# Another deal of query blocks over four cores, with the opening, the late query rows and the K-stage loads rearranged

### What does this kernel compute?

```python
# x: (2, 8192, 2048); 16 heads of 128
xn = layernorm(x)
q, k, v = xn @ Wq + bq, xn @ Wk + bk, xn @ Wv + bv
w = softmax(q @ k.T / sqrt(128) + causal_mask)      # per head
attn = (w @ v) @ Wo + bo
sc = xn @ Wr.T                                       # 32 experts
g = softmax(sc) * top2_mask(sc); g = g / (g.sum(-1) + 1e-8)
ffn = einsum('bts,btsr,srh->bth', g, einsum('bth,shr->btsr', xn, U), V)
ffn = ffn * (0.9 + 0.2 * (g @ sigmoid(attr @ Wa)))   # rank 16
out = x + attn + ffn
```

### What was edited?

The deal goes from 28, 16, 12 and 8 owned blocks to 29, 15, 10 and 10. Blocks 0, 1 and 2, which have few keys, all go to place 3. The groups of the attention are now listed by hand; place 3 has four groups in place of three. The first 8 query rows of a place go as before; the others are loaded after the V stage into the second half of the weight buffer W2, normalized there, and transposed by DMA straight into the operand buffer, with no way through memory. The first four rows' normalization and the first eight evictions stand ahead of the branch by place. The store of the first normalized chunk waits for the last piece of the K weights. In the K stage, transposes for the next chunk are issued one quarter of a chunk earlier. Three of the six buffers for attention output lie elsewhere.

```diff
-OWN = [
-    list(range(3, 31)),
-    [2] + list(range(31, 46)),
-    [0, 1] + list(range(46, 56)),
-    list(range(56, 64)),
+GROUPS = [
+    [[3, 4, 5], [6, 7, 8], [9, 10, 11], [12, 13, 14], [15, 16, 17], [18, 19, 20],
+     [21, 22, 23], [24, 25, 26], [27, 28, 29], [30, 31]],
+    [[32, 33, 34], [35, 36, 37], [38, 39, 40], [41, 42, 43], [44, 45, 46]],
+    [[47, 48, 49], [50, 51, 52], [53, 54], [55, 56]],
+    [[0, 57, 58], [1, 59, 60], [2, 61], [62, 63]],
 ]
+OWN = [[b for g in groups for b in g] for groups in GROUPS]
 NBMAX = max(len(o) for o in OWN)
 
 UNITS = 12
 OST = 130
-NOST = 6
+NOST, NOST_R = 6, 3
...
+        self.nv_rows = min(8, self.nb)
         self.lnv = {}
-        for j in range(self.nb):
-            self.lnv.setdefault(j * (self.e - 8) // self.nb, []).append(j)
+        for j in range(self.nv_rows):
+            self.lnv.setdefault(j * (self.e - 8) // self.nv_rows, []).append(j)
...
+        self.qgroups, self.group_of = [], {}
+        for g in GROUPS[self.p]:
+            lo = len(self.group_of)
+            self.qgroups.append(list(range(lo, lo + len(g))))
+            for i in range(lo, lo + len(g)):
+                self.group_of[i] = len(self.qgroups) - 1
...
+        def xd_of(j):
+            return W2[:, 16384 + j % 8 * D: 16384 + (j % 8 + 1) * D]
...
-            xnt_store(0)
+            E.wait_ge(s_x4[3], 16)
             for m in range(8):
                 k_store(m)
                 if m == 1:
+                    E.wait_ge(s_wk[7], 16)
+                    xnt_store(0)
+                if m == 2:
...
-                    if q == 1 and c + 1 < nch:
+                    if q == 0 and c + 1 < nch:
                         transposes(c + 1)
...
+            def xq_transposes(m):
+                E.wait_ge(s_qmm, KT * (m - 1))
+                for j in P.qchunks[m]:
+                    E.wait_ge(s_nrm, P.e + j + 1)
+                    E.dma_start_transpose(
+                        out=xt(m % 2, 4)[:, j % 4], in_=xd_of(j)).then_inc(s_txq[m % 2][j % 4], 16)
...
-                    xq_load(m + 2)
+                    xq_transposes(m + 2)
...
+            if P.nb > 8:
+                E.wait_ge(s_vmm, P.nv)
+            for j in range(8, P.nb):
+                if j >= 16:
+                    m = (j - 8) // 4
+                    E.wait_ge(s_txq[m % 2][j % 4], 16 * (m // 2))
+                E.dma_start(out=xd_of(j), in_=xq[j * 128:(j + 1) * 128, :]).then_inc(s_xd[j % 8], 16)
...
-                E.wait_ge(s_xl[b], 16 * (len([c for c in range(nch) if (nch + c) % 2 == b]) + m // 2 + 1))
+                if m < 2:
+                    E.wait_ge(s_xl[b], 16 * (len([c for c in range(nch) if (nch + c) % 2 == b]) + 1))
+                else:
+                    for k in range(nblk):
+                        E.wait_ge(s_txq[b][k], 16 * (m // 2))
...
+            if P.nb > 8:
+                row_stats(E, P, P.e + 8)
+                for j in range(8, P.nb):
+                    if j + 1 < P.nb:
+                        row_stats(E, P, P.e + j + 1)
+                    row_norm(E, P, P.e + j)
...
+            row_stats(E, places[0], 0)
+            for i in range(4):
+                if i < 3:
+                    row_stats(E, places[0], i + 1)
+                row_norm(E, places[0], i)
...
+                    if c in (4, 7, 10, 13):
+                        j = 4 * (m + 2) + (c - 4) // 3
+                        if j < P.nb:
+                            row_rstd(E, P.e + j)
...
+            row_rstd(E, 0)
+            k_evictions(E, places[0], 0, 8)
```

More of the change, by code:

```diff
@@ L83, in __init__ @@
         self.routes = []
-        base = 0
         for c, blocks in enumerate(self.chunks):
@@ L87, in __init__ @@
             if mine:
-                self.routes.append((c, [b - blocks[0] for b in mine], base))
-                base += len(mine)
+                self.routes.append((c, [b - blocks[0] for b in mine],
+                                    [self.own.index(b) for b in mine]))
+        self.gts = [16 * sum(len(self.routes[i][1]) for i in range(r % 2, r + 1, 2))
+                    for r in range(len(self.routes))]
         self.qchunks = groups_of(list(range(self.nb)), 4)
         self.ochunks = groups_of(list(range(self.nb)), 4)
+        self.nv_rows = min(8, self.nb)
         self.lnv = {}
-        for j in range(self.nb):
-            self.lnv.setdefault(j * (self.e - 8) // self.nb, []).append(j)
+        for j in range(self.nv_rows):
+            self.lnv.setdefault(j * (self.e - 8) // self.nv_rows, []).append(j)
         self._attention()
@@ L98, in _attention @@
     def _attention(self):
-        self.qgroups = groups_of(list(range(self.nb)), 3)
+        self.qgroups, self.group_of = [], {}
[4 more added lines that the diff above has]
+                self.group_of[i] = len(self.qgroups) - 1
         units = []
@@ L176, in _memory @@
                 assert 7 * 2048 + 8192 <= at
-                self.ost_at = [take(768) for _ in range(NOST)]
+                self.ost_at = [take(768) for _ in range(NOST_R)]
         self.pt_at = [take(3072) for _ in range(3)]
@@ L191 @@
 W1_AT = 76032
-R_BYTES = W1_AT + 65536
+R_BYTES = W1_AT + 65536 + 256
 def build_nc():
@@ L247, in build_nc @@
         rc = e(nc.sbuf_tensor("rc", [128, 2 * 4], F32))
-        sc_e = e(nc.sbuf_tensor("sc_e", [128, 4 * S], F32))
-        sc_d = e(nc.sbuf_tensor("sc_d", [128, 4 * S], F32))
-        sc_t = e(nc.sbuf_tensor("sc_t", [128, 4 * S], F32))
+        sc = e(nc.sbuf_tensor("sc", [128, 12 * S], F32))
+        sc_bf = sc.bitcast(BF16)
+        sc_e, sc_d, sc_t = (sc[:, i * 4 * S:(i + 1) * 4 * S] for i in range(3))
         sm = e(nc.sbuf_tensor("sm", [128, 8 * 4], F32))
@@ L293, in build_nc @@
         s_xqs = sem("xq_store")
+        s_xd = [sem(f"xq_load{i}") for i in range(8)]
+        s_txq = [[sem(f"xq_transposed{i}_{k}") for k in range(4)] for i in range(2)]
         s_aw_mm, s_aw_exp, s_aw_v = sem("aw_mm"), sem("aw_exp"), sem("aw_dve")
@@ L355, in o_cols, with ost @@
             return pso[:, j * OST: j * OST + n]
+        def ost(P, g, n):
+            i = g % NOST
+            if i < NOST_R:
+                return rb(P.ost_at[i], n)
+            if i == NOST_R:
+                return wrs[:, 0:n]
+            return sc_bf[:, (i - NOST_R - 1) * 384:(i - NOST_R - 1) * 384 + n]
         def rows_of(ap, b0, nblk):
@@ L457, in v_store @@
                 ).then_inc(s_vst[m % 3], 16)
-            xt_load(1)
             for i in range(3):
@@ L462, in prog_sync @@
             E.dma_start(out=rf(BVB_AT, D), in_=bv_i).then_inc(s_bv, 16)
+            xt_load(1)
             gts = 0
             def gt_store(r):
-                _, mine, base = P.routes[r]
+                _, _, at = P.routes[r]
                 E.wait_ge(s_gtv, r + 1)
-                E.dma_start(out=gt_scr[:, base * 128:(base + len(mine)) * 128],
-                            in_=R[0:S, GT_AT[r % 2] // 2: GT_AT[r % 2] // 2 + len(mine) * 128]
-                            ).then_inc(s_gts[r % 2], 16)
+                for k, ob in enumerate(at):
+                    E.dma_start(out=gt_scr[:, ob * 128:(ob + 1) * 128],
+                                in_=R[0:S, GT_AT[r % 2] // 2 + k * 128: GT_AT[r % 2] // 2 + (k + 1) * 128]
+                                ).then_inc(s_gts[r % 2], 16)
+            def xq_transposes(m):
[4 more added lines that the diff above has]
+                        out=xt(m % 2, 4)[:, j % 4], in_=xd_of(j)).then_inc(s_txq[m % 2][j % 4], 16)
             def xq_load(m):
@@ L474, in xq_load @@
                 b = m % 2
[L475 to L479, removed]
+                E.wait_ge(s_vmm, P.vcount[nch - 2 + m, 3])
+                E.wait_ge(s_rmm, len([1 for rcn, _, _ in P.routes if rcn <= nch - 2 + m]))
                 if m == 0:
-                    E.wait_ge(s_xqs, 16 * P.nb)
+                    E.wait_ge(s_xqs, 16 * P.nv_rows)
                 E.dma_start(out=rb(XT_AT[b], len(blocks) * D).rearrange("p (b f) -> p b f", f=D),
@@ L534, in prog_sync @@
                 if m + 2 < nqc:
-                    xq_load(m + 2)
+                    xq_transposes(m + 2)
             for i in range(2):
                 E.wait_ge(s_qst[i], 16 * len(range(i, nqc, 2)))
-            for i in range(2):
-                E.wait_ge(s_gts[i], 16 * len(range(i, len(P.routes), 2)))
+            for r in range(max(0, len(P.routes) - 2), len(P.routes)):
+                E.wait_ge(s_gts[r % 2], P.gts[r])
             def gate_spread(sx):
@@ L556, in o_store @@
                                                       ].rearrange("(b p) f -> p b f", p=128),
-                    in_=rb(P.ost_at[g % NOST], len(qg) * 128).rearrange("p (b f) -> p b f", f=128),
+                    in_=ost(P, g, len(qg) * 128).rearrange("p (b f) -> p b f", f=128),
                 ).then_inc(s_ost[g % NOST], 16)
@@ L568, in ot_load @@
             def ot_load(dm):
-                last_g = (H - 1) * ngq + P.ochunks[dm][-1] // 3
```

(79 more changed lines are left out.)

### What did one profiled run look like?

The page is one execution under the profiler, slowest core; times in us unless marked ns, Lnnn a source line. Parts: engine busy times, 40 slices in busy tenths (PEclk is TensorE's granted clock), DMA queues, the critical chain, the costliest instruction groups (busy, mean ns, idle before and its releaser), DMA issues.

```text
span 3011.4 us, 51445 instructions; the slowest of 8 cores (2866.1 to 3011.4 us)
## 1 busy us (share of the span) xinstructions
PE 2953.4 (98%) x21884; PEld 1736.6 (58%) x21884; DVE 540.1 (18%) x1028; ACT 1126.1 (37%) x1098; POOL 84.8 (3%) x164
## 2 busy tenths in 40 slices
PE   5999999999999999999999999999999999999999
PEld 3444444444444444444444444488888888888844
DVE  3122222222111222222222221000000000000023
ACT  2222222222221000000000001399999999999900
POOL 1000000000000000000000000000000000000000
PEclk9999999999999999999999999999999999999999
DMA  9797887969974354332323222172242241131363
GB/s 172 149 197 159 164 172 161 175 157 160 176 146 129 100 147 113 86 104 71 94 96 84 92 68 103 76 221 80 90 143 79 80 139 66 66 125 66 68 151 111
DMA packets 287942, 363.99 MB, mean 121 GB/s; under 512 B 174545, under 2 KB 240274, under 8 KB 278738
## 3 DMA queue, kind: packets, MB, share of 16 engines
q1 hardware_dynamic: 260866, 204.14, 26.8%
q0 software_dynamic: 22080, 146.93, 21.6%
q10 hardware_dynamic: 4752, 9.44, 1.0%
HBM read 276.39 MB, written 121.96 MB: 132 GB/s over the span
## 4 chain that ended last, share of the span: by engine, by line
PE 91%; ACT 4%; DMA 3%; SPq 1%; issue 1%; DVE 1%; POOL 0%; another core or an unknown queue 0%; ACTq 0%; DVEq 0%; POOLq 0%
PE psa L774 29%; PE psa L735 21%; PE pso L881 13%; PE psa L857 12%; PE psa L901 4%; ACT rg L1215 4%; PE psa L808 4%; PE psf L735 3%; PE pso L735 3%; DMA w<-xb 2%; PE psa L905 1%; PE psf L841 1%; SPq L373 1%; DMA kt_scr<-rg 1%; DMA rg<-o_scr 0%
## 5 line engine op out<-in xcount | busy, mean ns | idle before, releaser
L1215 ACT ACTIVATE rg<-psa 128x1536 bf16<-128x1536 f32 x646 | 882.0, 1454 | 35.2 <-PE psa L857 31.6
L774 PE MATMUL psa<-w,rg 128*128 128x512 bf16 x4096 | 887.9, 380 | 5.0 <-DVE rg L1026 5.0
L735 PE MATMUL psa<-rg 128*128 128x512 bf16 x3104 | 680.4, 381 | 4.8 <-ACT rg L1153 4.3
L774 PEld LDWEIGHTS psa<-w,rg 128*128 128x128 bf16 x4096 | 401.1, 98 | 489.9 <-issue 9.3
L881 PE MATMUL pso<-rg 128*128 128x129 bf16 x7744 | 558.1, 221 | 3.3 <-DVE rg L1082 2.5
L857 PE MATMUL psa<-rg 128*128 128x128 bf16 (+2 forms) x4400 | 531.5, 260 | 4.7 <-issue 2.3
L735 PEld LDWEIGHTS psa<-rg 128*128 128x128 bf16 x3104 | 304.5, 98 | 374.5 <-issue 12.2
L881 PEld LDWEIGHTS pso<-rg 128*128 128x128 bf16 x7744 | 486.3, 98 | 46.2 <-issue 16.8
L857 PEld LDWEIGHTS psa<-rg 128*128 128x128 bf16 x4400 | 340.8, 98 | 59.7 <-issue 6.2
L1167 ACT ACTIVATE rg<-psa,bks 128x512 bf16<-128x512 f32 x194 | 133.1, 689 | 506.7 <-PE psa L735 471.2
L1026 DVE TENSOR_TENSOR rg<-psa,rg 128x512 bf16<-128x512 f32 x256 | 176.8, 693 | 762.6 <-PE psa L774 663.0
(11 more groups left out here) (88 smaller groups left out, 529.8 us busy)
## 6 DMA issues: line engine op xcount, KB each, us to landing
v_scr<-rg SPq DMA_DIRECT2D x64, 516.0 KB, 4.1
xnt_scr<-rg SPq DMA_DIRECT2D x16, 2048.0 KB, 14.2
kt_scr<-rg SPq DMA_DIRECT2D x64, 512.0 KB, 12.0
rg<-xnt_scr SPq DMA_DIRECT2D x16, 2048.0 KB, 10.0
rg<-v_scr POOLq DMA_DIRECT2D x15, 2064.0 KB, 13.7
rg<-xb POOLq DMA_DIRECT2D x60, 512.0 KB, 10.0
rg<-kt_scr POOLq DMA_DIRECT2D x15, 2048.0 KB, 8.8
rg<-wk POOLq DMA_DIRECT2D x8, 1024.0 KB, 56.3
```

What stands on the lines that cost most here:

```text
L735: mm = E.matmul(bank(s_ % 8, nblk * 128), w1_at(kt, kc), x[:, 0:nblk, kt, :], start=(kt == 0), stop=(kt == KT - 1))
L774: mm = E.matmul(bank(n % 6), x[:, k, kt, :], w2_at(kt, vc), start=(kt == 0), stop=(kt == KT - 1))
L1215: E.activation(out=rb(P.pt_at[t % 3], w), in_=psa[t % 2][:, 0:w], func=AF.Exp, bias=-C_SHIFT, scale=SCALE).then_inc(s_ex, 1)
```

### How long did it take before?

| | |
|---|---|
| time, median of 3 runs | 3014.32 us (3014.03 to 3082.24) |
| profiled execution | 3012.93 us, span of its slowest core (7) 3011.4 us |
| spans of cores 0 to 3 | 2871.6, 2978.1, 3005.0, 3004.5 us |
| spans of cores 4 to 7 | 2866.1, 2978.0, 3000.1, 3011.4 us |
| TensorE busy, core 7 | 2953.4 us (98% of the span) |
| ScalarE busy | 1126.1 us (37%) |
| VectorE busy | 540.1 us (18%) |
| chain of waits, largest shares | V matmuls (L774) 29%, K and V-stage matmuls in L735 21%, attention's L881 13% and L857 12% |

### Faster or slower?

New time over old: 0.9882, so faster.

The changed kernel takes 2982.16 us against 3014.32 us; the ratio is 0.9882, with a 95% interval of 0.9855 to 0.9908. That is 1.2% faster: clear of the noise, and within 2%. The range and the direction held. (Executions in which one die ran at a lower clock are left out of every ratio, count and comparison here; that is why a highest time can stand far above its median.)

The account below looks back on a forecast made before the run. The slowest of eight cores, each bound by nearly always busy TensorE, sets the time. The deal lowers the heaviest by about 18 us, opening and waits give places 1 and 3 2 to 10 more: 2986 us, range 2970 to 3003.

Parts of the forecast that it names:

- The prices: Unit costs from core 7's rows: 27.7 us per key block, 34.7 per owned block, 1.82 per block pair over 16 heads.
- the four terms: Work changes from the deal: place 0 +120.6 us to 2992, 1 +14.8 to 2993, 2 -29.0 to 2976, 3 -23.4 to 2988.
- The rows that leave the V stage of place 0: V and K stages: core 0's waits of 32.9 us for VectorE's evictions and 11.2 us for transposes shrink; place 0 gains 30 to 40 us.
- Places 1 and 3 gain 2 to 10 us from the opening and the shorter waits: Opening and waits: places 1 and 3 wait little, gain an estimated 2 to 10 us, and set the end almost level.
- The rival: Place 0's 21 late query rows, one needed each 13.8 us, fall 3 us behind each; it loses 63 us, ending near 3055.
- its sum: Deal alone, summed from the earlier spans: places 0 to 3 at 2992, 2993, 2976 and 2988 us, so about 2994 us.

### Why was the prediction right?

The prediction said 2986 us, between 2970 and 3003, with places 1 and 3 almost level at the end; measured were 2982.16 us, and cores 1, 3, 5 and 7 at 2979.4, 2975.1, 2977.9 and 2980.1 us. The main cause of the outcome is the deal: place 3, which set the time at 3011.4 us, lost 51 score pairs a head and took two owned blocks, and by that alone came to 2989.6 us. It pays only because the rearrangement (the opening, the late query rows, the K-stage loads) brings down the two places that would end last in its stead. The deal alone measured 0.9994 of before and the rearrangement alone 0.9986; both together measured 0.9882. The two are not simply added: by medians the rearrangement takes 4.5 and 1.2 us off cores 3 and 7 with the old deal, and 14.5 and 12.7 us with the new one. Why is open.

- *The prices.* One key block at 27.7 us, one owned block at 34.7 us and one pair at 1.82 us, taken from one core's rows, gave 120.6, 14.8, -29.0 and -23.4 us for the four places. With the deal alone the profiled spans moved by 112.7, 19.2, -37.0 and -21.8 us (cores 0, 1, 2 and 7). All four signs hold, and the four terms are off by 2 to 8 us. One execution wavers by a few us: by medians over nine executions the moves were 118.4, 14.4, -29.9 and -15.3 us, so the first three terms are within 3 us; for place 3, with -19.3 us on core 3, the term is 4 to 8 us too large.
- *The rows that leave the V stage of place 0.* The prediction said that place 0 gains 30 to 40 us when its later query rows are no longer worked on beside the V stage and the transposes of the K stage go out earlier. With the whole rearrangement core 0 gained 40.6 us over the deal alone. With the query rows put back alone, core 0 went from 2943.7 to 2985.2 us: 35.7 us of it are more waits, and 6.1 us the longer busy time of the same 2048 V matmuls (451.1 against 445.0 us), which goes with the lower clock seen at a wait. With the K-stage loads and transposes put back alone, core 0 ended 9.3 us later.
- *Places 1 and 3 gain 2 to 10 us from the opening and the shorter waits.* This term was sized too small. Over the deal alone core 1 gained 17.9 us (7.9 in the K stage, 8.7 in the V stage), core 3 14.2 and core 7 9.5; by medians 17.4, 14.5 and 12.7. The prediction took its rows from the waits of core 0 and none from the opening. The largest part is that the 2 MB store of the first normalized chunk goes out late: with it sent at once again, block 4 was ready 7.1 us later on core 7, and cores 1, 2 and 3 ended about 8 us later. On place 1 the query rows are a second part: with them put back alone, core 1's V stage took 3.5 us more. The other 5 us of its V stage are not accounted for.
- *The number came nearer than its terms, and that is luck.* With the middle of the 2 to 10 us, core 1 was forecast at 2987 us and core 7 at 2982; by medians they end at 2977.3 and 2977.8. The time of 2982.16 us is only 4 us under the forecast partly because the time stands about 2 us above the longest span of its execution (2981.83 over 2980.1), and because the latest of four level cores ends later than each does by its median; the sum had neither.
- *The rival: the 21 late query rows of place 0, now loaded, normalized and transposed while TensorE works on the queries, fall behind it and cost 63 us.* They did not: in the Q stage of core 0, 402 us long, no wait of TensorE is recorded, and its 402.6 us are the 388.6 of before and one block more.
- *What was not foreseen:* with the deal alone place 0 was uneven (core 4 at 2981 to 2983 us in three executions and at 3002 to 3014 us in six), and the time of the deal alone, 3008 us, lay 14 us over its sum. A sum of work gives the core's even level; the slowest of eight nearly level cores takes every one's bad execution. What makes place 0 uneven is open: none of the runs that put one part of the rearrangement back brought it back at that rate.

### What carries over to other kernels?

When cores work apart and each is bound by one engine, price a unit of each kind of work from that engine's rows and add them up for every core, not for the slowest alone: the new end is set by whoever comes next, and a gain that is off the end today can be what makes a new deal pay. A wait charged to an engine that is mostly idle is a question of order in its program: look at what that engine itself stood for, here a row that had not landed, because its load had been sent late. A large store that nobody needs soon, issued in the opening, is paid by the loads that everybody needs. An earlier first product is no gain by itself: look at what the stage waits for last.

### What did the runs show of the hardware?

- The same first instruction of VectorE, with its data there at about 10 us, ran at 10.1 us ahead of the branch by place and at 18.5 us behind it on place 3 (core 3; 16.4 on core 7; 17.9 and 18.6 in the kernel before). Behind the branch on place 0 it ran at 9.2 us (9.6 in the kernel before), and what it waited for was its row. The branch cost the last of four programs 6 to 8 us and the first nothing that shows. Up to 20 us, with the instruction behind the branch, the trace has 11 packets of the queues marked "instruction" on core 3 and none on core 0; with it ahead of the branch, 5 on core 3. The Trainium skill, in "Runtime: NRT & Kernel Launch", section "Instruction fetch mechanics", says that a branch taken out of the fetched pages has to fetch the target first; the trace agrees in that the idle time is shown as "issue" and that such packets stand in it on core 3.
- With the query rows put back, TensorE of core 0 stood from 585.2 to 608.2 us. Its granted clock was 0.81 from 585 to 590 us, 0.50 (the 1.2 GHz level) from 590 to 610, 0.81 from 610 to 615 and 1.00 (the 2.4 GHz level) after; with no stand, in the changed kernel, it was at 1.00 from 585 to 612 us.
- With a 2 MB store beside them, loads of 512 KB in the opening landed 54.5 us after issue on core 7, and 46.9 us with that store and the first K stores held back until they had landed.
